# A four-stage graph network kernel: one block for all stages, folded weights, another order of gathers and another form of the last product

### Which function is being tuned?

```python
def L0(x):
    for l in range(2):
        agg = segment_sum(x[src], dst, N)
        x = tanh((x + agg) @ W1[l] + b1[l]) @ W2[l] + b2[l]      # 64x64 weights
    return x
def L1(h):                                                        # r = src, c = dst
    m = relu(relu(concat(h[r], h[c]) @ eW1 + eb1) @ eW2 + eb2)    # 128 hidden
    m_i = segment_sum(m, r, N)
    return h + relu(concat(h, m_i) @ nW1 + nb1) @ nW2 + nb2
x = layernorm(x + L0(x))
x = layernorm(x + L1(x))
```

### What was edited?

All four stages are put in one block, each as functions called in turn by each engine; buffers of different stages share one tensor (`arena`), and semaphores stand in for the block ends where data needs them. The rings of gathered tiles grow from 8 to 10 slots. GpSimd's gathers no longer run a fixed number of windows ahead: `due` spreads them over the scatter rounds.

```diff
+def due(total, rounds, first, after):
+    span = rounds - 1 - after
+    return [min(total, first - (first - total) * u // span) for u in range(rounds)]
 # GpSimd, stage 1
-first_gathers = 12                     # windows ahead, 4 gathers each
-for u in range(-first_gathers, WINS):
-    ... gather window u + 12, then scatter window u
+to_gather, done = due(TILES, WINS, 56, 1), 0
+for u in range(WINS):
+    for k in range(done, to_gather[u]):
+        ...
+        gather(x, gat["s"], k, xs_all[:, k, :], g_in[b % TEN])
+    done = to_gather[u]
+    ...
+    scatter_add(agg0, scat["d"], u, added0, WIN)
 # GpSimd, stage 2 (before: two windows of 4 ahead, scatters one window behind)
+pool.wait_ge(added0, 16 * TILES)
+to_gather, done = due(TILES, WINS, 18, 3), 0
 # GpSimd, stage 3 (before: 5 steps ahead, scatters 2 steps behind)
+records_complete(pool)
+to_gather, done = due(2 * TILES, STEPS, 38, 7), 0
```

```diff
 # TensorE, end of stage 1 (VectorE copies w2T, w12, b12r out of bank[6])
+nc.tensor.transpose(bank[6][:, 0:P], w2bd[0][:, :], ident[:, :])
+nc.tensor.matmul(bank[6][:, P:2 * P], w2T[:, :], w1bd[1][:, :], start=True, stop=True)
+nc.tensor.matmul(bank[6][:, 2 * P:3 * P], b2w[:, :], w1bd[1][:, :], start=True, stop=True)
 # stage 2
-... matmul(bank[6][...], hd[...], w2bd[0][:, :], ...)    # + b2r
+... matmul(bank[6][...], hd[...], w12[:, :], ...)        # + b12r
 # stage 3, for the edge part (zeT, bank 4/5) and the node part (zdT, bank 0/1)
-nc.scalar.copy(zeT[:, t % 2, :], bank[4][:, 0:EW])
-nc.scalar.copy(zdT[:, t % 2, :], bank[0][:, :])
-nc.tensor.matmul(bank[5][:, 0:EW], w1bd[1][:, :], zeT[:, t % 2, :], ...)
-nc.tensor.matmul(bank[1][:, :], w1bd[1][:, :], zdT[:, t % 2, :], ...)
-nc.scalar.activation(the[...], bank[5][:, 0:EW], ACT.Tanh, bias=b1c[:, 1:2])
-nc.scalar.activation(thd[...], bank[1][:, :], ACT.Tanh, bias=b1c[:, 1:2])
+nc.scalar.activation(the[...], bank[1][:, 0:EW], ACT.Tanh, bias=b1c[:, 1:2])
+nc.scalar.activation(thd[...], bank[0][:, :], ACT.Tanh, bias=b1c[:, 1:2])
```

In stage 4 the loads of `h` and `hT` have semaphores apart from those of `msum` and are issued before the last scatters have landed; rings there go from 8 to 6 slots. The last product gets `nw2` as the stationary operand, two products of 512 columns that write the two halves of a bank's partitions, then a copy and four transposes:

```diff
 # TensorE
-for r in range(ROWS):
-    place = (1 - r % 2) * 512 + r // 2 * P
-    last = nc.tensor.matmul(bank[4 + a % 2][:, r * D:(r + 1) * D],
-                            hidN[:, a % 2, place:place + P], nw2[:, :], start=True, stop=True)
+for s in range(2):
+    last = nc.tensor.matmul(bank[4 + a % 2][(1 - s) * D:(2 - s) * D, :], nw2[:, :],
+                            hidN[:, a % 2, s * 512:(s + 1) * 512], start=True, stop=True)
+...                                    # a step later
+for q in range(4):
+    last = nc.tensor.transpose(bank[6 + a % 2][:, q * P:(q + 1) * P],
+                               onT[:, a % 2, q * P:(q + 1) * P], ident[:, :])
 # VectorE
+nc.vector.tensor_copy(onT[:, o % 2, :], bank[4 + o % 2][:, :])
```

More of the change, by code:

```diff
@@ L1 @@
+import math
 import concourse.bass as bass
@@ L27 @@
 MAGIC = 1597463007.0
-assert TILES % WIN == 0 and TABLE >= N + G * P and TABLE + SPARE >= PAD_ROW + P and LAST_PARTS * ROWS == N - (STEPS - 1) * CHUNK
+W_DMAS = 25
+NEWTON = 11
+assert TILES % WIN == 0 and TABLE + SPARE >= PAD_ROW + P and LAST_PARTS * ROWS == N - (STEPS - 1) * CHUNK
 assert ZDMAS * P * ZCOLS == TABLE * D
-DEEP = 8
 FOUR = 4
+SIX = 6
+TEN = 10
+ARENA = 37888
+ES = 2 * G
+EW = ES * D
+SS = ROWS + ES
 def here(t):
@@ new lines, in gnn_kernel @@
+        first = Area(0)
+        xs_all = first.tile(TILES, D)
+        zeros = first.tile(ZCOLS)
+        idx_rows = {n: first.tile(2, P).bitcast(i32) for n in "sd"}
+        idx_rowf = {n: first.tile(2, P) for n in "sd"}
+        away = {n: first.tile(TILES) for n in "sd"}
+        diff = first.tile(P).bitcast(i32)
+        sparei = first.tile(WIN).bitcast(i32)
+        spare = first.tile(WIN)
+        seen = first.tile(WIN, WIN * P)
+        cnt = {n: first.tile(WIN) for n in "sd"}
+        move = {n: first.tile(WIN) for n in "sd"}
@@ new lines, in gnn_kernel @@
+        second = first
+        as_ring = second.tile(TEN, G, D)
+        ye = second.tile(2, G * D)
+        yeT = second.tile(2, P)
+        hidE = second.tile(2, P)
+        ue = second.tile(2, WIN, D)
+        xin = second.tile(FOUR, 512)
+        ain = second.tile(FOUR, 512)
+        yd = second.tile(2, 512)
+        ydT = second.tile(2, 512)
+        hd = second.tile(2, 512)
+        xcen = second.tile(512)
+        xsum = second.tile(ROWS)
+        xmean = second.tile(ROWS)
+        recs = second.tile(FOUR, ROWS, 2 * D)
@@ new lines, in gnn_kernel @@
+        third = Area(0)
+        rch = third.tile(FOUR, ROWS, WIDE)
+        rg = third.tile(TEN, ES, WIDE)
+        third_rest = Area(third.at)
+        ze = third_rest.tile(2, EW)
+        zd = third_rest.tile(2, 512)
+        the = third_rest.tile(2, EW)
+        thd = third_rest.tile(2, 512)
+        rese = third_rest.tile(2, EW)
+        resd = third_rest.tile(2, 512)
+        sqe = third_rest.tile(2, EW)
+        sqd = third_rest.tile(2, 512)
+        ss = third_rest.tile(2, SS)
+        veps = third_rest.tile(SS)
@@ new lines, in gnn_kernel @@
+        half = third_rest.tile(SS).bitcast(i32)
+        root = third_rest.tile(4, SS)
+        square = third_rest.tile(SS)
+        factor = third_rest.tile(SS)
+        he = third_rest.tile(2, EW)
+        hrow = third_rest.tile(FOUR, 512)
+        heT = third_rest.tile(2, EW)
+        hTs = third_rest.tile(FOUR, 512)
+        hide = third_rest.tile(2, G * P)
+        me = third_rest.tile(2, G * D)
+        hmT = third_rest.tile(SIX, 1024)
+        xin5 = third_rest.tile(SIX, 512)
+        fourth = Area(0)
@@ L124, in gnn_kernel @@
+        ain5 = fourth.tile(SIX, 512)
+        hidN = fourth.tile(2, 1024)
+        base = fourth.tile(FOUR, 512)
+        res = fourth.tile(FOUR, 512)
+        sq = fourth.tile(2, 512)
+        fin = fourth.tile(2, 512)
+        onT = fourth.tile(2, 512)
+        ssum = fourth.tile(2, ROWS)
+        vep = fourth.tile(FOUR, ROWS)
+        std, rt, sqr, fac, rstd = (fourth.tile(2, ROWS) for _ in range(5))
+        assert fourth.at <= third.at
         turns = sem("turns")
-        g_in = ring("g_in", DEEP)
+        g_in = ring("g_in", TEN)
@@ L127, in gathered @@
         def gathered(stage, t):
[L128 to L131, removed]
+            each = (G, G, ES)
+            return 16 * (sum(each[:stage]) * uses(t % TEN, TEN) + each[stage] * turn(t, TEN))
+        idx_in, rows_out, w_clear, w_in = (sem(n) for n in ("idx_in", "rows_out", "w_clear", "w_in"))
@@ L166, in gnn_kernel @@
[L166 to L173, removed]
@@ new lines, in scatter_rows @@
+        def scatter_rows(dve, u, n, size, count, done):
+            for k in range(WIN):
+                first, width = k // size * size * P, (k % size + 1) * P
+                last = nc.vector.scalar_tensor_tensor(
+                    out=seen[:, k, 0:width], in0=rowbc[n][:, u % 2, first:first + width],
+                    scalar=col[n][:, u * WIN + k:u * WIN + k + 1],
+                    in1=before[:, WIN * P - width:WIN * P], op0=ALU.is_equal, op1=ALU.mult,
+                    accum_out=cnt[n][:, k:k + 1])
+            last.then_inc(cnt1, 1)
+            dve.wait_ge(cnt1, count)
+            tiles = slice(u * WIN, (u + 1) * WIN)
+            nc.vector.scalar_tensor_tensor(out=move[n][:, :], in0=cnt[n][:, :], scalar=1.0,
+                                           in1=away[n][:, tiles], op0=ALU.min, op1=ALU.mult).then_inc(move1, 1)
+            dve.wait_ge(move1, count)
+            nc.vector.tensor_tensor(scat[n][:, tiles], move[n][:, :], col[n][:, tiles], ALU.add).then_inc(done, 1)
@@ new lines, in gnn_kernel, with sync_second @@
+        LEAD2 = 3
+        def sync_second(sp):
+            for t in range(-LEAD2, STEPS + 1):
+                a = t + 3
+                if here(a) and a % 2 == 1:
+                    u = a // 2
+                    if u >= 2:
+                        sp.wait_ge(eq2, u - 1)
+                    else:
+                        sp.wait_ge(scat1, WINS)
+                    sp.dma_start(rowbc["d"][:, u % 2, :], window_rows("d", u)).then_inc(rows2[u % 2], 16)
+                a = t + LEAD2
+                if here(a):
+                    if a >= FOUR:
+                        sp.wait_ge(yd2, a - FOUR + 1)
+                        sp.wait_ge(cen2, a - FOUR + 1)
+                    sp.dma_start(xin[0:parts(a), a % FOUR, :], chunk_of(x, a)).then_inc(xd_in[a % FOUR], 16)
+                    if a == 0:
+                        sp.wait_ge(added0, 16 * TILES)
+                    sp.dma_start(ain[:, a % FOUR, :], chunk_of(agg0, a)).then_inc(xd_in[a % FOUR], 16)
+                a = t - 1
+                if here(a):
+                    sp.wait_ge(u_made, a + 1)
+                    sp.wait_ge(xc2, a + 1)
+                    sp.dma_start(rec_chunks[a, :, :, D:3 * D], recs[:, a % FOUR, :, :]).then_inc(u_out[a % FOUR], 16)
@@ new lines, in gpsimd_second @@
+        def gpsimd_second(pool):
+            pool.wait_ge(added0, 16 * TILES)
+            carry_waits(pool)
+            to_gather, done = due(TILES, WINS, 18, 3), 0
```

(280 more changed lines are left out.)

1422 lines of the change are left out of this document (525 added, 897 removed).

### What does the profiler show before the change?

How to read it: one execution, slowest core, us unless ns; L and a number is a source line. 1 busy time by engine, 2 the same in 40 slices (tenths; PEclk the granted TensorE clock), 3 DMA queues, 4 the chain that set the end, 5 groups by cost and what they waited for, 6 DMA issues and landing times. The chain is left out here.

```text
span 2674.3 us, 37655 instructions
## 1 busy us (share of the span) xinstructions
PE 1773.2 (66%) x10294; PEld 1384.4 (52%) x10294; DVE 1576.3 (59%) x5225; ACT 946.3 (35%) x2060; POOL 1864.3 (70%) x1479
## 2 busy tenths in 40 slices
PE   0533334342477677777748787777777775899998
PEld 0533333331365565556535555555555553677776
DVE  1743333341476767666647777766677674455555
ACT  0000000000122222222225555545455453677776
POOL 7688888876688888888768778778788785122222
PEclk9999999999988988888879999999899897999999
DMA  9966666663587877877758777877777773988985
GB/s 381 304 150 141 136 149 145 144 152 51 142 205 202 209 200 201 202 197 197 174 183 219 217 222 220 218 205 203 203 214 211 201 212 78 272 271 266 275 271 188
DMA packets 503681, 537.04 MB, mean 201 GB/s; under 512 B 224254, under 2 KB 344844, under 8 KB 501684
## 3 DMA queue, kind: packets, MB, share of 16 engines
q1 hardware_dynamic: 382864, 437.57, 52.3%
q0 software_dynamic: 116032, 70.74, 19.5%
q10 hardware_dynamic: 4580, 26.32, 2.4%
HBM read 308.89 MB, written 225.55 MB: 200 GB/s over the span
## 5 line engine op out<-in xcount | busy, mean ns | idle before, releaser
L150 PE MATMUL bank<-xs_all,eq 128*128 128x64 f32 x980 | 219.8, 422 | 401.8 <-ACT vout L296 343.8
L150 PEld LDWEIGHTS bank<-xs_all,eq 128*128 128x128 f32 x980 | 212.5, 331 | 409.4 <-issue 350.7
L156 POOL DMA_INDIRECT agg<-vout,scat_d x196 | 321.2, 1639 | 99.3 <-issue 58.5
L156 POOL DMA_INDIRECT rec<-vout,scat_sum x196 | 323.9, 1652 | 70.9 <-issue 55.8
L156 POOL DMA_INDIRECT msum<-vout,scat_s x196 | 317.3, 1619 | 74.7 <-issue 71.7
L143 DVE TENSOR_SCALAR eq<-rowbc_d,col_d 128x128 f32<-128x128 int32 (+3 forms) x392 | 129.1, 404 | 343.0 <-PE bank L150 280.8
L1095 POOL TENSOR_TENSOR fin<-res,rstd 128x512 f32<-128x512 f32 x98 | 102.1, 1042 | 303.6 <-DVE rstd L968 283.6
L161 POOL DMA_INDIRECT as_ring<-agg,gat_s x196 | 203.0, 1036 | 67.9 <-issue 54.8
L161 POOL DMA_INDIRECT rg<-rec,gat_s x196 | 202.5, 1033 | 65.9 <-issue 58.2
L161 POOL DMA_INDIRECT rg<-rec,gat_d x196 | 199.0, 1015 | 59.7 <-issue 59.4
L161 POOL DMA_INDIRECT xs_all<-in_x_dram,gat_s x196 | 191.4, 977 | 64.9 <-issue 52.1
(11 more groups left out here) (138 smaller groups left out, 4655.2 us busy)
## 6 DMA issues: line engine op xcount, KB each, us to landing
rch<-rec SPq DMA_DIRECT2D x98, 768.0 KB, 5.4
rec<-recs SPq DMA_DIRECT2D x98, 512.0 KB, 4.2
agg<-zeros ACTq DMA_DIRECT2D x14, 1792.0 KB, 31.6
rowbc_d<-rows_dst SPq DMA_DIRECT2D x98, 256.0 KB, 3.6
rec<-zeros SPq DMA_DIRECT2D x98, 256.0 KB
msum<-zeros SPq DMA_DIRECT2D x98, 256.0 KB
ain<-agg SPq DMA_DIRECT2D x98, 256.0 KB, 5.0
h<-hrow SPq DMA_DIRECT2D x98, 256.0 KB, 2.4
```

The lines of the kernel that those rows point to most:

```text
L150: last = nc.tensor.matmul(psum[:, j * D:(j + 1) * D], pair(slot, i, j), values(i), start=(i == j), stop=(i == count - 1))
L156: nc.gpsimd.indirect_dma_start(table, bass.IndirectOffsetOnAxis(ap=index[:, first + j:first + j + 1], axis=0), vout[:, slot, j, :], None, ...
```

### How fast was the old version?

| what | value |
|---|---|
| time, median of 3 (lowest to highest) | 2681.48 us (2676.06 to 2683.04) |
| profiled execution, its own time / span | 2676.36 us / 2674.3 us |
| busy: PE, PE weight loads | 1773.2 us (66%), 1384.4 us (52%) |
| busy: DVE, ACT, POOL | 1576.3 us (59%), 946.3 us (35%), 1864.3 us (70%) |
| DMA | 537.04 MB in 503681 packets, mean 201 GB/s |
| granted TensorE clock, mean | 0.95 |
| gathers, GpSimd (4 groups of 196) | mean 977 to 1036 ns each |
| scatter-adds, GpSimd (3 groups of 196) | mean 1619 to 1652 ns each |
| stage 4, PE busy from 2290 to 2660 us | 370.00 us of 370.00 |

### What happened to the run time?

The edit cost 1.3% of the run time.

The kernel after took 2714.97 us (median of 7 runs, 2708.72 to 2720.35), the kernel before 2680.06 us (8 runs beside it). The ratio is 1.0133, with a 95% interval of 1.0118 to 1.0149: slower, where faster was forecast. The profiled execution has a span of 2713.8 us.

What follows compares the result with a forecast made beforehand. The prediction took GpSimd's issue of indirect transfers to bound stages 1 to 3 and TensorE stage 4. Its sum was 2681 - 67 + 10 = 2624 us, between 2575 and 2668 in 8 of 10 cases.

Steps and rivals of the forecast that it cites:

- early loads in stage 4: Start of stage 4: loads issued early were to win 7 us, part of the 67 us.
- the new form of the last product: Stage 4 on TensorE: eight small products become two of 512 columns plus four transposes, about +10 us.
- the work that folding takes out of stage 3: Stage 3: products and copies removed by folding are off the path, bound by GpSimd's transfers; given 0 us.
- The strongest way to end slower: Stage 4 halves serial, +43 us, and only 30 us won at the stage ends: 2695 us; slower by over 0.3%: 0.05.
- serial halves in stage 4: Stage 4: the two half-partition products run one after another on TensorE, 0.44 us more a step, 43 us in all.
- only 30 us won at the stage ends: Stage ends: wins mostly absent because landings, not block ends, set them; 30 us instead of about 67.
- the head of stage 1: Start of stage 1: GpSimd idles 13.1 us; eight more gathers fill about 10.
- its tail: Stage 1's tail: GpSimd only scatters, waiting 2.36 us in some ten windows; gathers spread to the end hide about 22 us.
- the passage into stage 2: GpSimd idles 8.45 us ending stage 1 and 4.99 before stage 2's first scatter; together they shrink by about 9 us.
- Stage 2 with its end: Stage 2's tail and end, built like those of stage 1: an estimated win of 9 us.
- The tail of stage 3: End of stage 3: less GpSimd idle time, an estimated win of 10 us.
- Partial overlap: Stage 4: the two half-partition products overlap partly, between 43 us lost if serial and 40 won if side by side; about +10 us.

### Why was the prediction wrong?

The forecast was 2624 us, faster by 2%; the kernel took 2714.97 us, slower by 1.3%. The sum had 67 us won by GpSimd at the stage ends and by early loads in stage 4, 10 us lost by the new form of the last product, and nothing for the work that folding takes out of stage 3.

**Main cause.** Folding the weights takes the products with `w1bd[1]`, 256 and 512 columns a step, out of stage 3. That left TensorE waiting 2.30 us on average in each step, where it had waited 0.74, and most of the products behind the gap then ran at 1.2 GHz instead of 2.4 GHz: in one step read closely the granted clock was 0.52 for the first three microseconds and 0.96 for the next seven, and over the whole stage the median length of one group of them went from 275 to 421 ns. The loop through VectorE and ScalarE waits for just these products. It grew to about 10 us (10.09 in that step), longer than the 9.2 us that GpSimd needs for the step's six indirect transfers, so stage 3 went from 911.0 to 996.7 us. Three products of together the same size on constant data, with no use of their result, brought the kernel from 2714.97 to 2626.71 us; the `w1bd[1]` products and the copies ahead of them left out of stage 3 of the old kernel took it from 2678.75 to 2766.05 us. The two runs show it from both sides.

**The step that failed:** "the products and copies that folding takes out of stage 3 are off the path: I give them 0 us". That they were off the path was right: the loop at full clock is an estimated 8.3 us (10.09 less the 1.80 us that four groups of products lose at the lower clock), a step with the gap filled took 8.39 us, and GpSimd bound again there. That taking work off the path changes nothing was wrong. That work kept up the clock of the work on the path: this term is +86 us by the stage limits, and +87 us when only these products and copies were left out. The strongest way to end slower that the prediction named had two parts, serial halves in stage 4 and only 30 us won at the stage ends. The halves were not serial. The second part was closer to the truth than the 67 us that the sum gave to them: 35.1 us were won up to the first gather of stage 3. The clock, which made the kernel slower, is in neither.

The Trainium skill, "TensorE: Matmul & The Clock Gate", under "Loop structure matters more than you think", says that the loop nest decides whether products stay warm, with a wait for DMA in every round as its bad case. The trace agrees, with another kind of wait and a shorter one than the 8 us of its example: TensorE waited 2.4 us for VectorE, and the clock was 0.81 of full over 700 us of stage 3.

**Stage ends.** The prediction gave 10 us to the head of stage 1, 22 to its tail and 9 to the passage into stage 2: 41 us. Measured, stage 2's first scatter came 31.9 us earlier. From the first to the last scatter of stage 1 26.3 us were won, and 6.6 in the passage. The head won nothing: the first scatter started at 90.0 us, 89.1 before. GpSimd's idle time there fell from 13.10 to 8.85 us, but it still waited for ScalarE, which began to copy the first sums out at 88.8 us, behind its queue of zeroing and weight transfers. Stage 2 with its end won 3.1 us where 9 were given. The tail of stage 3 was to win 10; in the kernel with the gap filled stage 3 took 913.2 us, against 911.0, so nothing is seen of it.

**Stage 4.** The mechanism, products into the two halves of a bank side by side, was right, the size was not. Partial overlap was assumed, and a loss of 10 us. The two products took 1.01 us instead of the 1.72 of two full ones and the step 3.75 us instead of 3.90, although four transposes came in: about 14 us won in 98 steps. With the loads issued ahead, for which 7 us were given, the whole stretch from the last scatter to the end shrank by only 11.1 us. The Trainium skill, "TensorE: Matmul & The Clock Gate", Part 3 on packing small matmuls, says that small products into different column groups run concurrently. The trace agrees, for two halves of 64 columns in f32, at 1.01 against 1.72 us.

**What the sum would have been without the clock.** The kernel with the gap filled took 2626.71 us, next to the forecast of 2624, but that is partly luck. By its stage limits it won 33.5 us up to the first gather of stage 3, where 50 were given, lost 2.2 in stage 3, where 10 were to be won, and won 14.9 from there to the end, where the sum had a loss of 3. The terms were off by up to 18 us and cancelled.

### What carries over to other kernels?

Before taking work off an engine that is not the bottleneck, read the gap that it leaves: if TensorE then waits a few microseconds in each round, its clock can fall just where its products are on the loop that binds, and a loop that had slack becomes the bound. Check the granted clock and the length of single products inside one step, not only the mean over the stage. If the gap can't be closed by real work, try filler on constant data into a free part of a bank. Here it won 88 us of 2715, and the kernel with it was 52 us faster than the kernel before. Less of it may do little: a third won 17 us.

### What did the runs show of the hardware that was not expected?

- Repeated waits of 2.4 us, one in each step of about 10 us, went with the lower clock: 0.52 in the three microseconds behind such a wait, 0.96 in the seven after those. Over the stage the clock was 0.81 with a mean wait of 2.30 us, 0.84 with 2.03 and 0.98 with 1.19.
- Two f32 products of 512 columns with a stationary operand of 64 columns, written to the two halves of a bank's partitions, took 1.01 us together; two full ones took 1.72 us. A step was 3.75 us with them, 3.90 without.
- The same six transfers a step did or did not set the pace, depending on TensorE's clock: with the pauses between them they filled 792 of 795 us in the kernel before, 732 in the kernel after and, with the filler, 598 of 600.
- The clock column does not tell all. In stage 1 of the kernel before it reads 1.00, yet the very product that takes a median of 275 ns in stage 3 takes 421 ns there, and its weight load 333 ns instead of 192. 421 ns is also the median of the products behind the gap in stage 3 of the kernel after. The mean clocks of whole executions count stage 1 as full. Why the column reads so is open. Windows view of stage 1, then the product and its weight load (`PEld`) in stage 1 (`xs_all`) and in stage 3 (`me`):

```profile
110.00:560.00 450.00, 158.77 (x707) 153.03 (x706) 188.94 (x871) 13.04 (x35) 365.13 (x279) 1.00 0.67 153
```

```profile
L150 PEld LDWEIGHTS bank<-xs_all,eq x980: 285/333/338, 59.7 to 629.9; 128*128 128x128 f32 x196
L150 PE MATMUL bank<-xs_all,eq x980: 421/421/477, 59.7 to 630.0; 128*128 128x64 f32 x196
...
L150 PEld LDWEIGHTS bank<-me,eq x588: 186/192/333, 1383.4 to 2250.7; 128*128 128x128 f32 x196
L150 PE MATMUL bank<-me,eq x588: 275/275/447, 1383.5 to 2250.8; 128*128 128x64 f32 x196
```
